# Gathers and in-core picks of a graph network: more columns picked in four passes, picks by 16-bit halves in three, some VectorE operands in PSUM

## The diff under test

OFF, the columns picked in a chunk, goes from (18, 8, 8, 14, 10, 16, 10) to (18, 12, 12, 16, 14, 16, 10). In passes 1, 2 and 4 the table goes in as 16-bit halves: `pack` flips a bit of the 32-bit values where needed and collects what was flipped in one more word for each group of columns; TensorE picks both halves of every word as bf16 in 7 matmuls instead of 21 (14 instead of 21 in pass 4, with two groups), VectorE masks them into bf16 and sums them as 32-bit words, and `decode` puts the flipped bits back once a chunk. In passes 0, 3 and 4 the decay, the lists of indices, the logits and the exponentials that VectorE reads lie in PSUM (psA) instead of SBUF.

```diff
+CS = CJ + 2 * JB
+CW = CS + 17
 KM = 18
 KT = KM * NCH
-OFF = (18, 8, 8, 14, 10, 16, 10)
+OFF = (18, 12, 12, 16, 14, 16, 10)
 KP = KM // 2
+PACKED = (1, 2, 4)
+TOP, NEXT = 0x4000, 0x2000
+SAFE = 0x20000000
 OH = 2 * P * NB
 ROUND = 12582912.0
 HALF = NJ // 2
...
+        io28 = cst[:, CJ:CJ + 2 * JB]
+        io14 = v3(io28, 2)[:, :, 0]
+        pssame, psew, psio8, psio14 = (psA[0][:, o:o + n] for o, n in ((0, TC), (TC, TC), (2 * TC, 8), (2 * TC + 8, JB)))
+        PZ, PD = 128, 288
         samp = hcur[:, 0:NS].bitcast(I32)
         firstf, contc, cntf, fixf = (pcol[:, i:i + 1] for i in range(4))
...
+
+        def words(base, stride, units):
+            return lambda g, q: base[:, g * stride + q * units * JB:g * stride + (q + 1) * units * JB]
+
+        xpw, p2w = words(xp[:, :], 24 * JB, 17), words(ext[:, :], 54 * JB, 18)
         low = tuple(arena[:, 2496 + i * 896:2496 + (i + 1) * 896] for i in range(2))
         keys = [arena[:, 2496 + 1792 + i * P:2496 + 1792 + (i + 1) * P].bitcast(F16) for i in range(2)]
         inner = tuple(arena[:, i * 896:(i + 1) * 896] for i in range(3))
         wide = tuple(ext[:, i * 896:(i + 1) * 896] for i in range(2))
         spare = (hid[:, 0:896],)
-        PICK = (Pick(0, 16, xp16, low, (0, 1, 2)), Pick(1, 16, xp16, inner, (2,)), Pick(2, 16, xp16, inner, (2,)),
-                Pick(3, 20, p2a, low + spare, (0, 1, 2)), Pick(4, 33, p2b, low + spare, (0, 1, 2)),
+        PICK = (Pick(0, 16, xp16, low, (0, 1, 2)), Pick(1, 16, xpw, inner, (2,), groups=((0, 16),), units=17),
+                Pick(2, 16, xpw, inner, (2,), groups=((0, 16),), units=17),
+                Pick(3, 20, p2a, low + spare, (0, 1, 2)), Pick(4, 33, p2w, low + spare, (0, 1, 2), groups=((0, 17), (17, 33)), units=18),
                 Pick(5, 16, xp16, low + spare, (0, 1, 2), l3w1f[:, :], xT16, arena[:, 0:2496]),
                 Pick(6, 32, p3b, wide + spare, (0, 1, 2), l3w2f[:, :], xT32, ext[:, 2208:NJ * 54]))
...
+            def pick_words(pk, n, u):
+                W = 2 * JB * pk.units
+                b = pk.slots[(2 * n + u) % len(pk.slots)]
+                for g in range(NB):
+                    for q in range(len(pk.groups)):
+                        o = 512 * (q if len(pk.groups) == 2 else u)
+                        m = pe.matmul(psB[b][:, o:o + W], pk.onehot(n)[:, g, u * P:(u + 1) * P], pk.part(g, q).bitcast(BF16),
+                                      start=g == 0, stop=g == NB - 1)
+                return m
+
             def pick_halves(pk, done, to):
+                free = 2 if len(pk.slots) == 1 else 3
                 for s in range(done, to):
                     n, u = divmod(s, 2)
                     if n < pk.last:
                         pe.wait_ge(l_oh[n % 3], 16 * pk.landed(n))
-                        if n >= 1:
-                            pe.wait_ge(d_keep, pk.call0 + 2 * (n - 1) + u + 1)
-                        pick(pk, n, u).then_inc(t_pick, 1)
+                        if s >= free:
+                            pe.wait_ge(d_keep, pk.call0 + s - free + 1)
+                        pick_words(pk, n, u).then_inc(t_pick, 1)
                 return max(done, to)
 
             def typed_picks(pk):
...
+                elif k == 4:
+                    pick_halves(pk, 0, 2 * pk.last)
                 else:
                     for n in range(pk.last):
...
+
+            def pack(b, val, F, pk):
+                iv = val.bitcast(I32)
+                t, fix = (v3(sub[:, i * 462:i * 462 + JB * F].bitcast(I32), F) for i in range(2))
+                high = sub[:, 924:924 + JB].bitcast(I32)
+                unit = [v3(pk.part(b, q).bitcast(I32), JB) for q in range(len(pk.groups))]
+                v.drain()
+                v.scalar_tensor_tensor(t, iv, 1, iv, ALU.logical_shift_left, ALU.bitwise_xor)
+                v.drain()
+                v.tensor_scalar(fix, t, TOP, TOP, ALU.bitwise_and, ALU.bitwise_xor)
+                v.drain()
+                for q, (lo, hi) in enumerate(pk.groups):
+                    v.tensor_tensor(unit[q][:, 0:hi - lo, :], iv[:, :, lo:hi].rearrange("p j f -> p f j"),
+                                    fix[:, :, lo:hi].rearrange("p j f -> p f j"), ALU.bitwise_xor)
+                    v.tensor_tensor(t[:, :, lo:hi], fix[:, :, lo:hi], bc(shifts[:, 0:hi - lo], 1, JB), ALU.logical_shift_left)
+                    if hi - lo + 1 < pk.units:
+                        v.memset(pk.part(b, q)[:, (pk.units - 1) * JB:pk.units * JB], 0.0)
+                    n = hi - lo
+                    while n > 1:
+                        h = n // 2
+                        v.drain()
+                        v.tensor_tensor(t[:, :, lo:lo + h], t[:, :, lo:lo + h], t[:, :, lo + n - h:lo + n], ALU.bitwise_or)
+                        n -= h
+                    v.drain()
+                    v.tensor_scalar(high, t[:, :, lo], 1, SAFE, ALU.logical_shift_left, ALU.bitwise_and)
+                    v.drain()
+                    v.scalar_tensor_tensor(unit[q][:, hi - lo, :], high, SAFE + NEXT, t[:, :, lo], ALU.bitwise_xor, ALU.bitwise_or)
 
 
...
+            def spot_masks(pk):
+                tile, o = (XT, 0) if pk.k == 4 else (sub, 256)
+                return v3(tile[:, o:o + pk.off * 2 * JB], 2 * JB)
+
+            def found(pk):
+                o = 520 if pk.k == 4 else 0
+                return sub[:, o:o + pk.off * pk.units * len(pk.groups)]
+
+            def word_masks(pk, c):
+                v.drain()
+                v.tensor_tensor(spot_masks(pk), bc(hlk[:, (c + 1) * KM - pk.off:(c + 1) * KM], 2, 2 * JB),
+                                bc(io28, 1, pk.off), ALU.is_equal)
+
+            def keep_words(pk, n, u):
+                W, two = 2 * JB * pk.units, len(pk.groups) == 2
+                b = pk.slots[(2 * n + u) % len(pk.slots)]
+                size = W * len(pk.groups)
+                to = picked.bitcast(BF16)[:, u * size:(u + 1) * size]
+                spots = bc(spot_masks(pk)[:, 2 * (n % pk.pairs) + u, :], 1, pk.units)
+                v.wait_ge(t_pick, pk.call0 + 2 * n + u + 1)
+                v.drain()
+                if two:
+                    v.tensor_tensor(to.rearrange("p (b f x) -> p b f x", b=2, x=2 * JB),
+                                    psB[b][:, :].rearrange("p (b w) -> p b w", b=2)[:, :, 0:W].rearrange("p b (f x) -> p b f x", x=2 * JB),
+                                    bc(spots, 1, 2), ALU.mult).then_inc(d_keep, 1)
+                else:
+                    v.tensor_tensor(v3(to, 2 * JB), v3(psB[b][:, u * 512:u * 512 + W], 2 * JB), spots, ALU.mult).then_inc(d_keep, 1)
+
+            def place_words(pk, n):
+                U = pk.units * len(pk.groups)
+                i = n % pk.pairs
+                v.drain()
+                v.tensor_reduce(found(pk)[:, 2 * i * U:2 * (i + 1) * U], v3(picked[:, 0:2 * U * JB], JB), AX.X, ALU.add)
+
+            def decode(pk, c, width):
+                U, n = pk.units, pk.off
+                tile, o = (XT, 400) if pk.k == 4 else (sub, 600)
+                bits = v3(tile[:, o:o + n * pk.F].bitcast(I32), pk.F)
+                at = (c % 2) * TC * 36
+                to = v3(gb[:, at + (TC - n) * width:at + TC * width].bitcast(I32), width)
+                word = v3(found(pk).bitcast(I32), U * len(pk.groups))
+                v.drain()
+                for q, (lo, hi) in enumerate(pk.groups):
+                    v.tensor_tensor(bits[:, :, lo:hi], bc(word[:, :, q * U + hi - lo], 2, hi - lo), bc(shifts[:, 0:hi - lo], 1, n),
+                                    ALU.logical_shift_right)
+                v.drain()
+                for q, (lo, hi) in enumerate(pk.groups):
+                    v.scalar_tensor_tensor(to[:, :, lo:hi], bits[:, :, lo:hi], TOP, word[:, :, q * U:q * U + hi - lo],
+                                           ALU.bitwise_and, ALU.bitwise_xor)
+
             def half_step(pk, s, width):
                 n, u = divmod(s, 2)
                 if n:
-                    if u == 0 and (n - 1) % pk.pairs == 0:
-                        masks(pk, (n - 1) // pk.pairs)
-                    keep(pk, n - 1, slice(u, u + 1))
+                    c, i = divmod(n - 1, pk.pairs)
+                    if u == 0 and i == 0:
+                        word_masks(pk, c)
+                    keep_words(pk, n - 1, u)
                     if u == 1:
-                        place(pk, n - 1, width)
+                        place_words(pk, n - 1)
+                        if i == pk.pairs - 1:
+                            decode(pk, c, width)
 
             def typed_step(pk, n, width):
...
+                v.tensor_copy(psio8, io8)
+                v.tensor_copy(psio14, io14)
+
             def weighted_pass():
+                lists_to_psum()
                 done = picks(0, 0, PICK[0].until(-1, 1), 16)
                 pr = v3(prod[:, 0:TC * 24], 24)
                 for c in range(NCH):
                     s = c % 2
                     v.wait_ge(l_typ, 16)
```

(94 more changed lines are left out.)

## The computation

```python
# L0: weighted sum of neighbours
messages = x[src] * edge_probs[:, None] * weight
out = jax.ops.segment_sum(messages, dst, num_segments=N_NODES)
# L1, twice (NREPEATS = 2): a 16x16 matrix for each edge, then a GRU cell
w = jax.nn.relu(edgefeats @ fnet_w1 + fnet_b1) @ fnet_w2 + fnet_b2
W = w.reshape(-1, nc, nc)
m = jnp.einsum('ei,eio->eo', hx[edge_src], W)
agg = jax.ops.segment_sum(m, edge_dst, num_segments=n_nodes)
# L2, twice (3 heads of 32, then 1 of 32): softmax over the edges of a node
e = jax.nn.leaky_relu(alpha_s[src] + alpha_d[dst], SLOPE)
m = jax.ops.segment_max(e, dst, num_segments=N)
p = jnp.exp(e - m[dst])
z = jax.ops.segment_sum(p, dst, num_segments=N)
alpha = p / (z[dst] + 1e-16)
out = jax.ops.segment_sum(h[src] * alpha[:, :, None], dst, num_segments=N)
# L3, twice: one weight matrix for each of 8 edge types
agg = s / jnp.clip(cnt, 1.0)[:, None]
out = out + agg @ W[r]
```

## Where the time went without the edit

| | before |
|---|---|
| median of 3 runs | 24750.14 us (24705.97 to 24761.54) |
| profiled execution: its time / its span | 24703.6 us / 24702.3 us |
| granted clock of TensorE, mean | 0.883 |
| PE busy | 19828.3 us (80%), 124988 matmuls |
| PEld busy (weight loads) | 13345.9 us (54%) |
| DVE busy | 14221.7 us (58%), 31398 instructions |
| ACT busy | 1123.5 us (5%) |
| POOL busy | 18400.7 us (74%), 18458 instructions |
| chain that ended last | POOL 72%, issue 22%, PE 3%, DVE 1% |

### One profiled run, no edit

One profiled execution on the slowest core, in us unless ns is written; L12 is line 12 of the kernel. 1 busy time (PEld: TensorE's weight loads), 2 busy tenths in 40 slices (PEclk: granted clock), 3 DMA queues, 4 the chain that ended last, 5 costly groups with the idle time before them and its releaser, 6 DMA issues.

```text
span 24702.3 us, 328868 instructions
## 1 busy us (share of the span) xinstructions
PE 19828.3 (80%) x124988; PEld 13345.9 (54%) x124988; DVE 14221.7 (58%) x31398; ACT 1123.5 (5%) x2172; POOL 18400.7 (74%) x18458
## 2 busy tenths in 40 slices
PE   6688778888788888766767477777689999988885
PEld 6688744444444454455555333333378887544443
DVE  6577667777667777656666534333356666333333
ACT  0000000000000000100000000000010000000000
POOL 7777777777777777777777677777757777677776
PEclk9899889999889999888888688888789999799997
DMA  5344422222122222133333222222233333222221
GB/s 155 99 131 132 118 51 54 54 54 54 41 54 54 54 54 54 37 90 99 100 102 102 59 67 72 70 71 72 63 97 112 112 113 106 53 58 59 59 58 42
DMA packets 1190681, 1902.10 MB, mean 77 GB/s; under 512 B 398267, under 2 KB 766709, under 8 KB 1180669
## 3 DMA queue, kind: packets, MB, share of 16 engines
q1 hardware_dynamic: 596752, 1670.28, 20.0%
q0 software_dynamic: 590528, 209.38, 8.6%
q10 hardware_dynamic: 1837, 1.39, 0.0%
HBM read 1258.97 MB, written 620.63 MB: 76 GB/s over the span
## 4 chain that ended last, share of the span: by engine, by line
POOL 72%; issue 22%; PE 3%; DVE 1%; DMA 0%; SPq 0%; ACT 0%; DVEq 0%; ACTq 0%; POOLq 0%
POOL gb L516 70%; PE psB L811 1%; POOL ext L531 1%; POOL ext L506 1%; PE psA L800 1%; SPq L338 0%; PE psB L829 0%; PE psB L834 0%; DVE Sb L1104 0%; PE psB L687 0%; DVE prod L1139 0%; PE psA L823 0%; DVE prod L1429 0%; DVE prod L1424 0%; ACT prod L584 0%
## 5 line engine op out<-in xcount | busy, mean ns | idle before, releaser
L687 PE MATMUL psB<-xp,arena 128*128 128x224 bf16 x58170 | 6007.3, 264 | 688.1 <-DVE arena L1007 620.0
L687 PEld LDWEIGHTS psB<-xp,arena 128*128 128x128 bf16 x58170 | 5701.0, 100 | 1443.3 <-issue 820.6
L687 PE MATMUL psB<-ext,arena 128*128 128x280 bf16 (+1 forms) x20874 | 3376.7, 325 | 1238.0 <-DMA arena<-oh_d 1223.6
L749 PE MATMUL psB<-w2as,hid 128*128 128x512 f32 x6448 | 3298.3, 643 | 845.3 <-DVE prod L1139 845.3
L687 PEld LDWEIGHTS psB<-ext,arena 128*128 128x128 bf16 x20874 | 2092.5, 101 | 2488.1 <-DMA arena<-oh_d 1253.6
L516 POOL DMA_INDIRECT gb<-tab2b,srci x2604 | 2720.4, 1045 | 793.6 <-issue 793.6
L516 POOL DMA_INDIRECT gb<-tab1b,srci x2728 | 2636.2, 966 | 848.8 <-issue 831.1
L516 POOL DMA_INDIRECT gb<-tab1a,srci x2728 | 2633.7, 965 | 842.8 <-issue 831.1
L516 POOL DMA_INDIRECT gb<-tab3b,typi x2604 | 2492.8, 957 | 913.7 <-issue 793.3
L516 POOL DMA_INDIRECT gb<-tab2a,srci x2356 | 2610.3, 1108 | 718.2 <-issue 718.2
L1139 DVE TENSOR_TENSOR prod<-psB,gb 128x1024 f32<-128x1024 f32 x1612 | 1974.1, 1225 | 1829.0 <-PE psB L749 953.1
(11 more groups left out here) (315 smaller groups left out, 15979.8 us busy)
## 6 DMA issues: line engine op xcount, KB each, us to landing
arena<-oh_d SPq DMA_DIRECT2D x1324, 448.0 KB
oh_d<-arena SPq DMA_DIRECT2D x558, 448.0 KB
hid<-oh_d SPq DMA_DIRECT2D x515, 448.0 KB
ext<-oh_d SPq DMA_DIRECT2D x207, 448.0 KB
S2a<-Sb SPq DMA_DIRECT2D x62, 1404.0 KB
S2b<-Sb SPq DMA_DIRECT2D x62, 884.0 KB
S3a<-Sb SPq DMA_DIRECT2D x62, 832.0 KB
gb<-tab1a,srci POOLq DMA_INDIRECT x2728
```

The source lines that it names most:

```text
L687: m = pe.matmul(psB[b][:, u * 512:u * 512 + W], pk.onehot(n)[:, g, u * P:(u + 1) * P], pk.part(g, i), start=g == 0 and i == 0, stop=g == N ...
L749: m = pe.matmul(psB[g % 2][:, i * 512:(i + 1) * 512], hid[:, o:o + P], w2as[:, :], start=True, stop=True)
```

## Forecast, written ahead of the run

The prediction took GpSimd to bound every gather pass. It summed 440 (tab1a, tab1b) + 450 (tab2a) + 480 (tab2b) + 40 (in_x) - 50 (packing) = 1360 us saved, so 23,400 us, range 23,130 to 23,830 us.

## Timing with the edit

Change in run time: -6.7%.

| | before | after |
|---|---|---|
| median | 24751.27 us (4 runs, 24705.97 to 24761.54) | 23096.26 us (4 runs, 23092.39 to 23099.0) |
| ratio after / before | | 0.9335, 95% interval 0.9318 to 0.9351 |
| profiled execution, span | 24702.3 us | 23091.0 us |
| clock granted to TensorE, mean | 0.883 | 0.924 |
| PE / DVE / POOL busy | 80% / 58% / 74% | 87% / 70% / 73% |

What follows compares the result with a forecast made beforehand.

Steps and rivals of the forecast that it cites:

- GpSimd is the bound, and a gather costs its mean duration plus issue: Every gather pass: GpSimd bounds; a gather costs 1.274 us on tab1a, 1.413 us on tab2a, 1.349 us on tab2b.
- 275 and 145 us for gathers over tab2a and tab2b that are no longer held up: Tab2a and tab2b: a PSUM operand brings gathers to 965 ns, worth 319 and 188 us, of which 275 and 145 counted.
- 52.5 us for a chunk of 52 columns over tab1a and tab1b: Tab1a and tab1b: GpSimd needs 51 us, but engines hand PSUM to each other, so 52.5 us a chunk, 220 us saved each.
- What the engines were said to need: Chunk over tab1a and tab1b: TensorE stays near 49 us; VectorE, at 40 us, grows by about 7 us.
- Packing between the passes, 50 us: Between passes: packing the table gets an allowance of 50 us, subtracted from the saving.
- In_x was put at 40 us: Pass in_x: 40 us counted as saved with an operand in PSUM.
- A falling clock as the way to end slower: Tab2b: TensorE's clock falls to half, 44 us become 77 in each of 62 chunks, 25,500 us; chance of slower 0.03.

## Review

### Why the kernel got faster, and why the prediction was too cautious

**The main cause.** GpSimd's gathers, one indirect DMA of 128 rows each, set the pace of the kernel before in the five passes that the change touches, at 0.94 us and 0.30 us of issue each when undisturbed. The change takes 868 of them away, which picks by 16-bit halves make room for on TensorE, and keeps VectorE from holding up those that remain over tab2a and tab2b, by giving it one operand in PSUM. Of the 1611 us between the two profiled executions 525 lie in tab1a and tab1b, where there are fewer gathers, and 1104 in tab2a and tab2b: there 510 us by fewer gathers and 593 by shorter ones, whose mean fell from 1108 to 945 and from 1045 to 948 ns.

Measured apart: the PSUM operands alone gave 729 us of 24,781; without them the rest of the change gave 1218 us (23563.39 against 24781.11); both together gave 1655 us of 24,751. In the profiled executions the three are 617, 1138 and 1611 us, so the whole is 144 us less than the sum of its parts. That is the loss over tab2b, 171 us, less some 27 us that the other stretches gain: over tab2b the PSUM operands save 257 us alone, and 86 us (3035 to 2949 us) when more picks already break up the runs of scans.

The added columns pay only with picks by halves: with the PSUM operands in both, thirds and more columns took 24,343 us, halves and old columns 24,080, thirds and old columns 24,052, halves and more columns 23,096.

**GpSimd is the bound, and a gather costs its mean duration plus issue: right for the kernel before, and after the change over tab2a and tab2b.** There the chain of work that ended last lies 94% on gathers and their issue. Over tab2a 124 gathers at 1.413 us and 2232 x 0.163 us of shorter gathers make 539 us; 540 were measured. Over tab2b 248 gathers at 1.349 us and 2356 x 0.097 us make 564 us, and 564 were measured. Over tab1a and tab1b GpSimd is no longer alone: the chain lies 80% on TensorE's matmuls there, and 0.6% on gathers.

**275 and 145 us for gathers over tab2a and tab2b that are no longer held up: the step that failed, by its size.** The mechanism was right: VectorE's scans with two SBUF operands held these gathers up, and an operand in PSUM alone took them to 946 ns. But the prediction let them fall only to the 965 ns of tab1a, which made 319 and 188 us, and then counted 275 and 145 of these for no reason in the profile. The gathers over tab1a were themselves held up, 58 us in all, by scans that read two SBUF operands there too. The floor was the median, 944 ns in every pass, and the gathers over tab2a and tab2b came down to it: 364 and 229 us. This term is short by 173 us, 86 by the wrong floor and 87 by the discount. The prediction also named scans alone; of the 648 us that these gathers spent over 944 ns each before, 494 were with scans and 129 with products.

**52.5 us for a chunk of 52 columns over tab1a and tab1b, where it took 55.9 before: too long by 0.8 us, 85 us in both passes.** What the engines were said to need was right: VectorE went from 40.1 to 47.1 us for a chunk (busy 2729.27 of 3000 us, where a chunk took 51.75), TensorE from 48.9 to 48.0. They fitted beside GpSimd's 40 x (0.954 + 0.298) = 50.1 us better than allowed; GpSimd waited 105 us in all over tab1a for VectorE, 1.7 us for a chunk. This is the one place where the change made GpSimd wait for a chunk to be consumed, and it has used up the room: the chain lies on TensorE. With the same added columns in picks by thirds, at the full clock, a chunk takes 56.7 us and GpSimd waits 356 us over tab1a.

**Packing between the passes, 50 us: right**, the stretches between the passes grew by 43 us. In_x was put at 40 us without a reason and gave 29; its gathers went from 980 to 966 ns, not to the median. Of the 295 us by which the forecast was short, the gathers make 173, the chunks 85, the small terms -7, and 44 the distance between the profiled execution and the median of the kernel before.

**A falling clock as the way to end slower: did not happen.** The granted clock went from 0.93 to 0.99 over tab1a and from 0.88 to 0.96 over tab2b, where TensorE had been idle for 12 and 23% and now was for 7 and 9%.

In the changed kernel with only the scans' decays back in SBUF the mean gather was 1060 ns over tab2a and 953 over tab2b; with all operands back, 1109 and 984. The difference is in the main that of the products of the fetched rows and their weights, which account for 71 and 70 us of gather time over the median with all operands back and for none with their weights in PSUM.

What stays open is why a run of scans holds a gather or lets it pass. Over tab1a, whose scans kept both operands in SBUF, 49 of 61 runs of 15 scans held a gather before the change and 6 of 60 after it. After it the gathers start at the same places of the run in 54 of the 60, 0.5, 1.7 and 3.0 us in, and none of these was held; before, their starts were spread over it. That GpSimd now waits for VectorE in most chunks would put the two in step, but this is not shown. Over tab2a gathers that started 1.7 us into a run were held.

### What to carry to other kernels

Read the median and the longest of a group of gathers beside its mean: here the gap between median and mean was time for which VectorE held them up, and the median was the floor to reckon with. Where GpSimd issues the DMAs that set the pace, one PSUM operand in VectorE's back-to-back operations can be worth much: 617 us by the profiled executions and 729 by the medians here, as much as some 500 to 580 gathers at 1.25 us. Work moved from a bound engine to another pays only as far as that one has room, so make its work cheaper first: here the same added columns cost 291 us with picks by thirds and won 983 us with picks by halves, which over tab1a and tab1b stream 6664 columns through TensorE for two picked ones instead of 9408.

### What the runs showed of the hardware

- A gather was held until a whole run of 22 back-to-back scans ended, 4.31 us for 0.94, and not until the scan that it met. In the pass over tab2a 113 of 122 such runs held a gather, which ended 0.82 us after the run (median). The gather before it met the same run and passed in 0.97 us, and so did nearly all that started in the first 1.1 us of a run: one of 117 was held, and 105 of the 122 that started between 1.1 and 2.7 us. Runs of five or six scans cost a gather 0.14 us at most in the chunk shown, and a single product of 1.88 us with two SBUF operands held one to 1.59 us. The Trainium skill, "SBUF — State Buffer", section "SBUF: two separate sides", calls the shared pair an exclusive lock held for the whole instruction; the trace shows the wait lasting over many, and the measurement decides.
- The mean duration of a matmul is not its pace. With wide picks by thirds TensorE had no gap over tab2b, at the full clock: 17,290 matmuls of 462 columns in 3400 us are 197 ns each, where the records give a mean of 358 ns; an estimate of one column a cycle at the 2.4 GHz of the full clock gives 193 ns. Picks by halves are cheaper since they stream fewer columns, 14 x 476 for 42 x 224 for two picked columns over tab1a. That is 2744 less, 1.1 us by the same estimate, and TensorE's busy time for a chunk with six pairs was 54.6 us by thirds and 48.0 us by halves, 1.1 us less a pair; the picks by halves also take a third of the matmuls there, and what that alone gives was not measured.
